# A GpSimd-fed centring on ScalarE and a K projection in two column halves, in an embedding, attention and mixture-of-experts tower

## The chip, the cores and the metric

One core of one Trainium2 chip runs the whole program in one launch. The metric is device time in microseconds, the median of the runs shown; lower is better. Engines are named as in the profile: PE is TensorE (matmul; PEld its weight loads), DVE is VectorE, ACT is ScalarE, POOL is GpSimd, SP is SyncE, which issues most DMAs.

## The reference

2048 token ids out of a vocabulary of 128 go through one layer. Because only 128 different tokens exist, the layer's position-wise parts are the same for equal tokens; attention over the sequence weighs each vocabulary row by how often it occurs.

```
h  = rms_norm(rms_norm(emb[ids]) * norm_weight @ proj.T)
x1 = layernorm(h)
q, k, v = split(x1 @ w_qkv.T + b_qkv)
h  = h + (softmax(q @ k.T / sqrt(512)) @ v) @ w_out.T + b_out
x2 = layernorm(h)
routing = softmax(x2 @ gate_w.T + gate_b) + expert_bias      # top 2 of 8 experts
out = h + sum over e of comb[:, e] * (silu(x2 @ w_gate[e].T) * (x2 @ w_up[e].T)) @ w_down[e].T
```

Everything is float32, 512 wide; an expert has 704 inner columns.

## The kernel before

The kernel works on the 128 vocabulary rows, one on each partition, and at the end copies the rows out to the 2048 positions by matmuls with a one-hot matrix (`gather`, L920). The five engines have hand-written instruction streams that run in the order written; semaphores are the only links between them.

Large products are made at float32 accuracy from three products of a faster format: each operand is split into a high part (a copy on ScalarE that rounds: `qkv_hi` L385, `split_hi` L359, `turned_hi_half` L400) and a low part (the difference, a `tensor_tensor` on VectorE: `qkv_lo` L574, `split_lo` L500, `turned_lo_half` L598). TensorE then sums high x high, low x high and high x low into one PSUM bank.

The stretch around the change, in the order of the data:

- The projected embeddings lie in two half banks, `ps_h` (L764). VectorE takes the moments (L581, L583), then subtracts the mean from each half, `x1` (L586), TensorE transposes the halves (L736), ScalarE and VectorE split them (L402, L601). The scale of the norms is applied later, as a factor on Q, K and V.
- Beside that ScalarE and VectorE split the three weights V, Q, K (L388, L576), in chunks of 128 rows. The first three chunks of V come ahead of x1's transposes on ScalarE.
- The factors of the norms are a power, which GpSimd computes at L346 from what VectorE gives it at L613. Its other arithmetic is at L349 and L351, for the second norm.
- `project(part)` (L781) is twelve matmuls of 512 columns into `ps_gu[:, part]`. V's transposes stand inside Q's products and Q's inside K's. ScalarE scales each result (L392 for V and Q, L425 for K, in halves), TensorE transposes it (L736), VectorE adds the bias (L595, L637).
- `value_out(n, c)` (L806) makes one of eight chunks of V times the output weights. The chunks are strewn between the steps of the attention so that TensorE has work while the others make the softmax: the scores (L821), their maximum (L642), the exponential (L438), its transpose (L826), the count-weighted copy (L645) and the weight sum (L830).
- `attend` (L832) makes the attention's product for half of the columns from `vo`, which ScalarE centres (L431). VectorE turns it into half of `x2` (L652), TensorE transposes that (L736), and both engines split it. Half FIRST is the columns 256 to 511, half LATER the others.
- `first_gate_up_sum` (L845) is the first expert half's product, with the routing columns beside it. Its weight splits and the next unit's stand between the attention's steps on ScalarE (`split_hi`) and VectorE (`split_lo`, L506). The following fifteen halves are `gate_up_chunk` (L874, matmuls at L883), then come the down products (L915) and the gathers (L929).

Of the kernel before, what the change touches and what calls it, by code (L numbers as in the profile page):

```python
# [22 lines left out]
ALU = mybir.AluOpType  # L23
# [13 lines left out]
def tower_program(nc, ids, embT, cols, rows, projT, wqkvT, woT, gate_up, down_left, down_right, out):  # L37
    T = out.shape[0]
    DC = embT.shape[1]
# [27 lines left out]
    with ExitStack() as ctx:  # L67
# [85 lines left out]
        def st(i, n=1):  # L153
            return stat[:, i:i + n]
# [6 lines left out]
        k_scale, k_bias = st(57), st(58, DC)  # L161
        mean, var, s_h, k_x1 = mv[:, 0:1], mv[:, 1:2], scales[:, 0:1], scales[:, 1:2]
# [19 lines left out]
        weight_sum, attn_sum = ps_t[:, 1, P:P + 1], ps_x[:, HW:HW + 1]  # L182
        k_bank = [ps_t[:, 0, 0:HW], ps_x[:, 0:HW]]
# [33 lines left out]
        x1_ready, hb_ready, x1_turned, x1T_hi_ready, x1T_lo_ready = (  # L217
            sem(n) for n in ("x1_ready", "hb_ready", "x1_turned", "x1T_hi_ready", "x1T_lo_ready"))
# [40 lines left out]
        def split_slot_free(eng, u):  # L259

            if u == SPLIT - 1:
                eng.wait_ge(qkv_done, 3)
            if u >= SPLIT:
                eng.wait_ge(unit_done, u - SPLIT + 1)
# [65 lines left out]
        @block.gpsimd  # L330
        def _(pool):
            pool.memset(ident_b[:], 0.0).then_inc(zeroed, 1)
            pool.memset(ident[:], 0.0).then_inc(zeroed, 1)
            pool.wait_ge(zeroed, 2)

            for square, n in ((ident_b, TB), (ident, P)):
                pool.affine_select(out=square[:], in_=square[:], compare_op=ALU.not_equal, fill=1.0,
                                   base=0, pattern=[[-1, n]], channel_multiplier=1).then_inc(consts, 1)
            pool.iota(row_index[:], [[0, 1]], base=0, channel_multiplier=1,
                      allow_small_or_imprecise_dtypes=True).then_inc(consts, 1)  # L340
            pool.memset(exponent[:], -0.5).then_inc(consts, 1)
            pool.memset(ones[:], 1.0).then_inc(consts, 1)

            pool.wait_ge(scale_step, 3)
            pool.wait_ge(consts, 4)
            pool.tensor_tensor(scales, u2, exponent[:], ALU.pow).then_inc(scales_ready, 1)  # L346

            pool.wait_ge(squared, 2)
            pool.tensor_scalar(u3, squares[:, 0:1], squares[:, 1:2], LN_EPS, ALU.add, ALU.add).then_inc(squared, 1)  # L349
            pool.wait_ge(squared, 3)  # L350
            pool.tensor_tensor(k2, u3, exponent[:, 0:1], ALU.pow).then_inc(k2_ready, 1)  # L351
# [3 lines left out]
        def _(act):  # L355
# [42 lines left out]
            qkv_hi(0, wv_in, range(3))  # L398

# [17 lines left out]

            sum_wo(0)
            qkv_scaled(1)
            for c in range(1, DC):  # L420
                sum_wo(c)
            act.wait_ge(k_scale_ready, 1)
            act.wait_ge(qkv_done, 3)
            for n in range(2):
                act.activation(qkv[:, 2, half_cols[n]], ps_gu[:, 2, half_cols[n]], ACT.Copy,  # L425
                               scale=k_scale).then_inc(qkv_ready, 1)
# [72 lines left out]
        def _(dve):  # L499
# [85 lines left out]
            for n in range(2):  # L585
                dve.tensor_scalar(x1[:, half_cols[n]], ps_h[n], mean, None,  # L586
                                  ALU.subtract).then_inc(x1_ready, 1)
# [33 lines left out]
            for n in range(2):  # L621
# [5 lines left out]
                              ALU.subtract).then_inc(gate_split, 1)  # L627
            dve.wait_ge(hb_ready, 2)
# [3 lines left out]
            add_bias(1, ps_gu[:, 1], q_turned, q_ready)  # L632
# [13 lines left out]
            split_lo(0, SPLIT_ORDER[2])  # L646
# [10 lines left out]
            attended_half(FIRST, 1)  # L657
            split_lo(0, SPLIT_ORDER[3])
# [74 lines left out]
        def _(pe):  # L733
# [42 lines left out]
            for n in range(2):  # L776
                pe.wait_ge(x1_ready, n + 1)
                turn(ps_t[:, n], x1[:, half_cols[n]], x1_turned, 2)
            keep_busy(2, ps_gu[:, 2], HW)

            def project(part, between=None):  # L781

                for n, (x, w) in enumerate(((x1T_hi, wqkv_hi), (x1T_lo, wqkv_hi), (x1T_hi, wqkv_lo))):
                    if n == 2 and between:
                        between()
                    for c in range(DC):
                        pe.wait_ge((x1T_hi_ready, x1T_lo_ready, x1T_hi_ready)[n], c // 2 + 1)
                        pe.wait_ge((wqkv_hi_done, wqkv_hi_done, wqkv_lo_done)[n], part * DC + c + 1)
                        ins = pe.matmul(ps_gu[:, part], x[:, c], w[part][:, c], start=(n == 0 and c == 0),  # L789
                                        stop=(n == 2 and c == DC - 1))  # L790
                ins.then_inc(qkv_done, 1)
# [5 lines left out]
            project(0)  # L797
            pe.wait_ge(absent_widened, 1)
            pe.matmul(scores, absent_wide[:], ident[:], start=True, stop=False)
            project(1, between=lambda: turn_part(0, v_turned))  # L800
            project(2, between=lambda: turn_part(1, q_turned))
# [10 lines left out]
            for n in range(2):  # L812
                pe.wait_ge(qkv_ready, 3 + n)
                if n == 1:
                    pe.wait_ge(hb_ready, 2)
                turn(k_bank[n], qkv[:, 2, half_cols[n]], k_turned, 2)
# [11 lines left out]
            value_out(LATER, 1)  # L828
# [11 lines left out]
            attend(FIRST, 1)  # L840
            value_out(LATER, 2)
# [155 lines left out]
```

## Time and profile before

| | |
|---|---|
| median of 3 runs | 144.89 us (144.59 to 145.18) |
| the profiled execution's own time | 145.25 us |
| its span in the profile | 143.5 us |
| PE busy | 135.7 us, 95% of the span |
| DVE busy | 120.7 us, 84% |
| ACT busy | 105.4 us, 73% |
| POOL busy | 3.9 us, 3% |
| TensorE's granted clock | 0.999 of full speed |

The profile is of one execution. A line like L736 is a line of the kernel; where a helper emits an instruction, all its uses have one line. Matmuls are pipelined: the duration of one is longer than the distance to the next, so merged groups (x12 and a time) show what a matmul costs. In timeline rows the first number is the start, the second the time up to the end of the last one merged; brackets give idle time of the engine just before and who ended it.

### The profile page before, as it was taken

The page shows a single profiled execution, that of the slowest core. Times are in us where ns is not written, and L with a number is a line of the kernel's source. Part 1 is how long each engine was busy: PE and PEld are TensorE (multiplying, and loading weights), DVE is VectorE, ACT ScalarE, POOL GpSimd, SP SyncE. Part 2 cuts the span into 40 slices and gives each one's busy share as a digit, 9 for nine tenths or more (in the row PEclk, how much of TensorE's full clock was granted, in tenths as well). Part 3 has the DMA queues.
Part 4 walks back from the last instruction along what each step waited for, and adds up shares of the span by engine and source line. Part 5 has one row for each costly group of instructions (what it writes and reads, how often), then busy time and mean ns, then how long its engine had stood idle before and what let it go on. Part 6 is the DMA issues. An engine that isn't in the chain of part 4 may idle for free.

```text
span 143.5 us, 2524 instructions
## 1 busy us (share of the span) xinstructions
PE 135.7 (95%) x904; PEld 126.8 (88%) x904; DVE 120.7 (84%) x186; ACT 105.4 (73%) x188; POOL 3.9 (3%) x14
## 2 busy tenths in 40 slices
PE   7999999999999999999999999999999999999750
PEld 2896686779999999999999999999999999999650
DVE  2949996889999999989999999999999999622260
ACT  3237977869999888898987788998997689122340
POOL 2000400003000000000000000000000000000000
PEclk9999999999999999999999999999999999999999
DMA  3998999996869899999999899999989900367096
GB/s 101 409 423 357 360 426 432 414 421 292 301 224 358 339 327 371 314 325 389 330 374 330 325 412 320 330 407 378 373 362 339 408 35 0 116 235 249 25 311 237
DMA packets 9595, 44.76 MB, mean 312 GB/s; under 512 B 864, under 2 KB 4976, under 8 KB 6256
## 3 DMA queue, kind: packets, MB, share of 16 engines
q1 hardware_dynamic: 9440, 44.58, 82.0%
q8 instruction: 7, 0.11, 0.3%
q10 hardware_dynamic: 144, 0.02, 0.1%
q14 instruction: 4, 0.03, 0.1%
HBM read 40.41 MB, written 4.19 MB: 311 GB/s over the span
## 4 chain that ended last, share of the span: by engine, by line
PE 89%; ACT 5%; DVE 2%; issue 1%; DVEq 0%; ACTq 0%
PE ps_gu L883 41%; PE ps_acc L915 12%; PE ps_x L915 10%; PE ps_gu L929 3%; PE ps_t L894 3%; PE ps_gu L852 3%; PE ps_acc L743 3%; PE ps_gu L789 3%; PE ps_t L929 2%; ACT interT_hi L388 2%; ACT slot_hi L388 1%; PE ps_x L764 1%; PE ps_acc L764 1%; PE ps_gu L752 1%; PE ps_t L736 1%; PE ps_gu L809 1%
## 5 line engine op out<-in xcount | busy, mean ns | idle before, releaser
L366 ACT ACTIVATE slot_hi<-raw 128x704 fp32r<-128x704 f32 x64 | 46.8, 788 | 0.0
L883 PE MATMUL ps_gu<-slot_hi,x1T_hi 128*128 128x352 f32 x120 | 39.8, 332 | 0.0
L883 PE MATMUL ps_gu<-slot_hi,x1T_lo 128*128 128x352 f32 x120 | 38.8, 324 | 0.0
L883 PE MATMUL ps_gu<-slot_lo,x1T_hi 128*128 128x352 f32 x120 | 38.8, 323 | 0.0
L518 DVE TENSOR_TENSOR slot_lo<-raw,slot_hi 128x1408 fp32r<-128x1408 f32 x24 | 38.2, 1625 | 0.5 <-ACT slot_hi L366 0.4
L510 DVE TENSOR_TENSOR slot_lo<-raw,slot_hi 128x816 fp32r<-128x816 f32 (+3 forms) x32 | 26.0, 886 | 0.0
L368 ACT ACTIVATE slot_hi<-raw 128x816 fp32r<-128x816 f32 (+3 forms) x32 | 22.8, 783 | 1.8 <-PE ps_acc L915 1.0
L883 PEld LDWEIGHTS ps_gu<-slot_hi,x1T_hi 128*128 128x128 f32 x120 | 22.6, 188 | 0.1
L883 PEld LDWEIGHTS ps_gu<-slot_lo,x1T_hi 128*128 128x128 f32 x120 | 22.6, 188 | 0.0
L883 PEld LDWEIGHTS ps_gu<-slot_hi,x1T_lo 128*128 128x128 f32 x120 | 22.6, 188 | 0.0
L506 DVE TENSOR_TENSOR slot_lo<-raw,slot_hi 128x704 fp32r<-128x704 f32 x16 | 13.7, 884 | 0.2 <-ACT slot_hi L366 0.2
L374 ACT ACTIVATE qkv<-ps_gu,stat 128x352 f32<-128x352 f32 x16 | 8.8, 553 | 6.7 <-PE ps_gu L883 6.7
L915 PE MATMUL ps_acc<-slot_hi,interT_hi 128*128 128x272 f32 x44 | 12.9, 292 | 0.0
L915 PE MATMUL ps_acc<-slot_lo,interT_hi 128*128 128x272 f32 x44 | 12.7, 288 | 0.0
L915 PE MATMUL ps_acc<-slot_hi,interT_lo 128*128 128x272 f32 x44 | 12.6, 287 | 0.0
L915 PE MATMUL ps_x<-slot_lo,interT_hi 128*128 128x240 f32 x44 | 12.1, 276 | 0.0
L915 PE MATMUL ps_x<-slot_hi,interT_hi 128*128 128x240 f32 x44 | 12.1, 275 | 0.0
L915 PE MATMUL ps_x<-slot_hi,interT_lo 128*128 128x240 f32 x44 | 12.1, 275 | 0.0
L532 DVE SCALAR_TENSOR_TENSOR qkvT<-qkv,router,ps_gu 128x352 f32<-128x352 f32 x16 | 9.2, 576 | 0.0
L276 DVE COPY raw<-ps_gu 128x272 f32<-128x272 f32 (+2 forms) x9 | 4.3, 483 | 5.2 <-PE ps_gu L929 5.1
L274 ACT ACTIVATE raw<-ps_gu 128x272 f32<-128x272 f32 (+2 forms) x9 | 3.8, 429 | 6.6 <-PE ps_gu L929 6.4
L915 PEld LDWEIGHTS ps_x<-slot_lo,interT_hi 128*128 128x128 f32 x44 | 8.4, 190 | 0.0
(174 smaller groups left out, 222.9 us busy)
## 6 DMA issues: line engine op xcount, KB each, us to landing
raw<-gate_up SPq DMA_DIRECT2D x15, 1408.0 KB, 8.0
raw<-down_left SPq DMA_DIRECT2D x4, 1496.0 KB, 8.0
raw<-down_right SPq DMA_DIRECT2D x4, 1320.0 KB, 6.7
raw<-wqkvT SPq DMA_DIRECT2D x3, 1024.0 KB, 8.8
out<-raw SPq DMA_DIRECT2D x4, 544.0 KB, 3.2
raw<-gate_up SPq DMA_DIRECT2D x2, 704.0 KB, 10.8
raw<-projT SPq DMA_DIRECT2D x2, 512.0 KB, 4.3
wo<-woT SPq DMA_DIRECT2D x1, 1024.0 KB, 13.9
```

The costliest lines, as they stand in the source:

```text
L366: act.activation(gate_part(slot_hi, u)[:, k, :, 0:HALF], gate_raw(u, k), ACT.Copy).then_inc(hi_done, 1)
L368: act.activation(down_part(slot_hi, u, k), down_raw(u, k), ACT.Copy).then_inc(hi_done, 1)
L374: act.activation(silu[:, u % 2], ps_gu[:, 2 * (u % 2), 0:HALF], ACT.Silu, scale=k2).then_inc(silu_done, 1)
L388: act.activation(wqkv_hi[part][:, c], (wv, wq, wk)[part][:, c], ACT.Copy).then_inc(wqkv_hi_done, 1)
L506: dve.tensor_tensor(gate_part(slot_lo, u)[:, k, :, 0:HALF], gate_raw(u, k), gate_part(slot_hi, u)[:, k, :, 0:HALF].bitcast(F32), ALU.subtr ...
L510: dve.tensor_tensor(down_part(slot_lo, u, k), down_raw(u, k), down_part(slot_hi, u, k).bitcast(F32), ALU.subtract).then_inc(lo_done, 1)
L518: dve.tensor_tensor(slot_lo[:, u % SPLIT, 0:GATE_COLS].rearrange("p (c n) -> p c n", n=HALF + EXPERTS)[:, 2 * k:2 * k + 4, 0:HALF], raw[:, ...
L532: dve.scalar_tensor_tensor(out=inter[:, s * HALF:(s + 1) * HALF], in0=silu[:, u % 2], scalar=comb[:, e:e + 1], in1=ps_gu[:, 2 * (u % 2) + ...
L743: pe.matmul(bank[:, 0:n_cols], zeros[:].to_broadcast([P, P]), zeros[:].to_broadcast([P, n_cols]), start=True, stop=True)
L883: ins = pe.matmul(ps_gu[:, 2 * (u % 2) + g, 0:HALF], x[:, c], w[:, c, g, 0:HALF], start=(c == 0 and n == 0), stop=(c == DC - 1 and n == 2))
L915: ins = pe.matmul(acc[n], x[:, pair * CHUNKS + c], w[:, c], start=False, stop=(last and c == b - 1 and m == 2))
L929: ins = pe.matmul(gather_bank[i % GATHER_BANKS][:, k * OUT_COLS[n]:(k + 1) * OUT_COLS[n]], onehot[:, token:token + P], part[:, out_cols[n] ...
```

## The change

ScalarE makes the second half of x1 (an activation with bias), for which GpSimd first makes the negated mean; VectorE makes only the first half. K's projection is made in two column halves of 256, twelve matmuls each, into two banks, `k_part`: bank 2 and bank 0 of `ps_gu`, the latter holding V's transposes before. ScalarE scales the first half while TensorE works on the second, whose last four products come behind the first half's transposes. Two of the sums of the output weights (`sum_wo`) come between K's two scalings. On VectorE Q's bias comes ahead of centring `hb`, and one low split comes behind the first half of x2. On TensorE one `value_out` chunk moves behind the first attention product. `qkv_done` counts to four.

```diff
--- before.py
+++ after.py
@@ -159,6 +159,7 @@
         spare, bn_halves = st(34, 2), st(36, 12)
         hb_sum, hb_mean, h2_mean, squares, minus_rinv = st(48, 2), st(50), st(52), st(54, 2), st(56)
         k_scale, k_bias = st(57), st(58, DC)
+        minus_mean = st(62)
         mean, var, s_h, k_x1 = mv[:, 0:1], mv[:, 1:2], scales[:, 0:1], scales[:, 1:2]
         logits, expd, routing, top, marked, comb = (router[:, i, :] for i in range(6))
 
@@ -180,6 +181,8 @@
         ps_h = [ps_x[:, 0:HW], ps_acc[:, 0:HW]]
         sumsq_wide, sumsq, scores = ps_gu[:, 3, 0:P], ps_gu[:, 3, 0:1], ps_t[:, 1, 0:P]
         weight_sum, attn_sum = ps_t[:, 1, P:P + 1], ps_x[:, HW:HW + 1]
+
+        k_part = [ps_gu[:, 2, 0:HW], ps_gu[:, 0, 0:HW]]
         k_bank = [ps_t[:, 0, 0:HW], ps_x[:, 0:HW]]
         gather_bank = [ps_gu[:, 0], ps_gu[:, 1], ps_gu[:, 2], ps_gu[:, 3], ps_t[:, 0], ps_t[:, 1]]
         GATHER_BANKS = len(gather_bank)
@@ -214,8 +217,9 @@
             sem(n) for n in ("embT_squared", "sumsq_done", "embT_scaled", "projected"))
         moments, c0_ready, scale_step, scales_ready = (
             sem(n) for n in ("moments", "c0_ready", "scale_step", "scales_ready"))
-        x1_ready, hb_ready, x1_turned, x1T_hi_ready, x1T_lo_ready = (
-            sem(n) for n in ("x1_ready", "hb_ready", "x1_turned", "x1T_hi_ready", "x1T_lo_ready"))
+        hb_ready, x1_turned, x1T_hi_ready, x1T_lo_ready = (
+            sem(n) for n in ("hb_ready", "x1_turned", "x1T_hi_ready", "x1T_lo_ready"))
+        x1_half_ready, mean_negated = [sem(f"x1_half_ready{n}") for n in range(2)], sem("mean_negated")
         wqkv_hi_done, wqkv_lo_done = sem("wqkv_hi_done"), sem("wqkv_lo_done")
         gate_split = sem("gate_split")
         qkv_done, qkv_ready, q_turned, k_turned, v_turned, q_ready, k_ready, v_ready = (
@@ -259,7 +263,7 @@
         def split_slot_free(eng, u):
 
             if u == SPLIT - 1:
-                eng.wait_ge(qkv_done, 3)
+                eng.wait_ge(qkv_done, 4)
             if u >= SPLIT:
                 eng.wait_ge(unit_done, u - SPLIT + 1)
 
@@ -341,6 +345,8 @@
             pool.memset(exponent[:], -0.5).then_inc(consts, 1)
             pool.memset(ones[:], 1.0).then_inc(consts, 1)
 
+            pool.wait_ge(moments, 3)
+            pool.tensor_scalar(minus_mean, mean, -1.0, None, ALU.mult).then_inc(mean_negated, 1)
             pool.wait_ge(scale_step, 3)
             pool.wait_ge(consts, 4)
             pool.tensor_tensor(scales, u2, exponent[:], ALU.pow).then_inc(scales_ready, 1)
@@ -396,6 +402,9 @@
             act.wait_ge(consts, 2)
             act.activation(ident_r[:], ident[:], ACT.Copy).then_inc(ident_ready, 1)
             qkv_hi(0, wv_in, range(3))
+            act.wait_ge(mean_negated, 1)
+            act.wait_ge(projected, 2)
+            act.activation(x1[:, half_cols[1]], ps_h[1], ACT.Identity, bias=minus_mean).then_inc(x1_half_ready[1], 1)
 
             def turned_hi_half(dst, n, source, count, ready):
                 act.wait_ge(source, count)
@@ -415,15 +424,18 @@
                 act.wait_ge(wo_in, 16)
                 act.activation(wo[:, c, 0:D], wo[:, c, 0:D], ACT.Copy, accum_out=wo[:, c, D:D + 1]).then_inc(wo_summed, 1)
 
+            def k_scaled(n):
+                act.wait_ge(qkv_done, 3 + n)
+                act.activation(qkv[:, 2, half_cols[n]], k_part[n], ACT.Copy, scale=k_scale).then_inc(qkv_ready, 1)
+
             sum_wo(0)
             qkv_scaled(1)
-            for c in range(1, DC):
-                sum_wo(c)
+            sum_wo(1)
             act.wait_ge(k_scale_ready, 1)
-            act.wait_ge(qkv_done, 3)
-            for n in range(2):
-                act.activation(qkv[:, 2, half_cols[n]], ps_gu[:, 2, half_cols[n]], ACT.Copy,
-                               scale=k_scale).then_inc(qkv_ready, 1)
+            k_scaled(0)
+            sum_wo(2)
+            sum_wo(3)
+            k_scaled(1)
 
             def vo_half(n, count):
                 act.wait_ge(vo_done, count)
@@ -582,9 +594,8 @@
             dve.wait_ge(moments, 2)
             dve.bn_aggr(mv, bn_halves).then_inc(moments, 1)
             dve.wait_ge(moments, 3)
-            for n in range(2):
-                dve.tensor_scalar(x1[:, half_cols[n]], ps_h[n], mean, None,
-                                  ALU.subtract).then_inc(x1_ready, 1)
+            dve.tensor_scalar(x1[:, half_cols[0]], ps_h[0], mean, None,
+                              ALU.subtract).then_inc(x1_half_ready[0], 1)
 
             dve.wait_ge(sumsq_done, 1)
             dve.tensor_scalar(c0, sumsq, RMS_EPS / D, RMS_EPS * RMS_EPS, ALU.mult,
@@ -625,11 +636,11 @@
             dve.tensor_tensor(gate_part(slot_lo, 0)[:, :, 0, HALF:], gate_w,
                               gate_part(slot_hi, 0)[:, :, 0, HALF:].bitcast(F32),
                               ALU.subtract).then_inc(gate_split, 1)
+            add_bias(1, ps_gu[:, 1], q_turned, q_ready)
             dve.wait_ge(hb_ready, 2)
             dve.tensor_scalar(hb_mean, hb_sum[:, 0:1], hb_sum[:, 1:2], 1.0 / D, ALU.add, ALU.mult).then_inc(hb_meaned, 1)
             dve.wait_ge(hb_meaned, 1)
             dve.tensor_scalar(hb[:], hb[:], hb_mean, None, ALU.subtract).then_inc(hb_centred, 1)
-            add_bias(1, ps_gu[:, 1], q_turned, q_ready)
             dve.wait_ge(k_bias_ready, 1)
             for n in range(2):
                 two = slice(2 * n, 2 * n + 2)
@@ -643,7 +654,6 @@
             split_lo(0, SPLIT_ORDER[1])
             dve.wait_ge(prob_turned, 1)
             dve.tensor_scalar(probT[:], ps_t[:, 0, 0:P], count[:], None, ALU.mult).then_inc(probT_ready, 1)
-            split_lo(0, SPLIT_ORDER[2])
             dve.wait_ge(weighed, 1)
             dve.reciprocal(rinv, weight_sum).then_inc(softmax_step, 1)
 
@@ -655,6 +665,7 @@
             dve.wait_ge(hb_centred, 1)
             dve.wait_ge(softmax_step, 2)
             attended_half(FIRST, 1)
+            split_lo(0, SPLIT_ORDER[2])
             split_lo(0, SPLIT_ORDER[3])
             turned_lo_half(x2T_lo, x2T_hi, FIRST, x2T_hi_ready, 1, x2T_lo_ready)
             split_lo(1, 0)
@@ -774,19 +785,19 @@
             ins.then_inc(sumsq_done, 1)
             keep_busy(3, ps_gu[:, 2], HW)
             for n in range(2):
-                pe.wait_ge(x1_ready, n + 1)
+                pe.wait_ge(x1_half_ready[n], 1)
                 turn(ps_t[:, n], x1[:, half_cols[n]], x1_turned, 2)
             keep_busy(2, ps_gu[:, 2], HW)
 
-            def project(part, between=None):
+            def project(part, dst, cols, between=(None, None, None)):
 
                 for n, (x, w) in enumerate(((x1T_hi, wqkv_hi), (x1T_lo, wqkv_hi), (x1T_hi, wqkv_lo))):
-                    if n == 2 and between:
-                        between()
+                    if between[n]:
+                        between[n]()
                     for c in range(DC):
                         pe.wait_ge((x1T_hi_ready, x1T_lo_ready, x1T_hi_ready)[n], c // 2 + 1)
                         pe.wait_ge((wqkv_hi_done, wqkv_hi_done, wqkv_lo_done)[n], part * DC + c + 1)
-                        ins = pe.matmul(ps_gu[:, part], x[:, c], w[part][:, c], start=(n == 0 and c == 0),
+                        ins = pe.matmul(dst, x[:, c], w[part][:, c, cols], start=(n == 0 and c == 0),
                                         stop=(n == 2 and c == DC - 1))
                 ins.then_inc(qkv_done, 1)
 
@@ -794,11 +805,21 @@
                 pe.wait_ge(qkv_ready, part + 1)
                 turn(ps_gu[:, part], qkv[:, part], done)
 
-            project(0)
+            def turn_k(n):
+                pe.wait_ge(qkv_ready, 3 + n)
+                if n == 1:
+                    pe.wait_ge(hb_ready, 2)
+                turn(k_bank[n], qkv[:, 2, half_cols[n]], k_turned, 2)
+
+            every = slice(0, D)
+            project(0, ps_gu[:, 0], every)
             pe.wait_ge(absent_widened, 1)
             pe.matmul(scores, absent_wide[:], ident[:], start=True, stop=False)
-            project(1, between=lambda: turn_part(0, v_turned))
-            project(2, between=lambda: turn_part(1, q_turned))
+            project(1, ps_gu[:, 1], every, between=(None, None, lambda: turn_part(0, v_turned)))
+            project(2, k_part[0], half_cols[0])
+            turn_part(1, q_turned)
+            pe.wait_ge(v_ready, 1)
+            project(2, k_part[1], half_cols[1], between=(None, None, lambda: turn_k(0)))
 
             pe.wait_ge(wo_in, 16)
             pe.wait_ge(v_ready, 1)
@@ -809,11 +830,7 @@
                 return pe.matmul(vo_bank[n], qkvT[:, 0, c], wo[:, c, wide_cols[n]], start=(c == 0), stop=(c == DC - 1))
 
             value_out(FIRST, 0)
-            for n in range(2):
-                pe.wait_ge(qkv_ready, 3 + n)
-                if n == 1:
-                    pe.wait_ge(hb_ready, 2)
-                turn(k_bank[n], qkv[:, 2, half_cols[n]], k_turned, 2)
+            turn_k(1)
             value_out(FIRST, 1)
             pe.wait_ge(q_ready, 1)
             for c in range(DC):
@@ -825,7 +842,6 @@
             pe.wait_ge(exp_ready, 1)
             pe.transpose(ps_t[:, 0, 0:P], prob[:], ident[:]).then_inc(prob_turned, 1)
             value_out(LATER, 0)
-            value_out(LATER, 1)
             pe.wait_ge(probT_ready, 1)
             pe.matmul(weight_sum, probT[:], ones[:], start=True, stop=True).then_inc(weighed, 1)
 
@@ -838,6 +854,7 @@
                 turn(ps_t[:, n], x2[:, half_cols[n]], x2_turned, 2)
 
             attend(FIRST, 1)
+            value_out(LATER, 1)
             value_out(LATER, 2)
             turn_x2(FIRST, 1)
             value_out(LATER, 3).then_inc(vo_done, 1)
```

## Rows read from the trace of the kernel before

**Rows 1.** Stretches: us, busy (instructions) of PE, PEld, DVE, ACT, POOL; PEclk, DMA share, GB/s.
```profile
12.25:35.00 22.75, 21.91 (x113) 17.14 (x112) 20.23 (x43) 19.40 (x44) 2.83 (x3) 1.00 0.97 396
35.00:98.00 63.00, 63.00 (x407) 62.56 (x406) 62.20 (x74) 56.27 (x93) 0.00 (x0) 1.00 0.91 337
```

**Rows 2.** Timeline of TensorE, V's transposes.
```profile
17.91 0.66 PE L736 MATMUL ps_gu<-ident,qkv 128*128 128x128 f32 x4 [0.27 <-ACT qkv L392]
```

**Rows 3.** Timeline of VectorE, x1, the weight splits, the steps to the norm factors.
```profile
10.80 0.48 DVE L586 TENSOR_SCALAR x<-ps_x,stat 128x256 f32<-128x256 f32 x1
11.20 0.48 DVE L586 TENSOR_SCALAR x<-ps_acc,stat 128x256 f32<-128x256 f32 x1
...
11.66 1.22 DVE L576 TENSOR_TENSOR interT_lo<-raw,interT_hi 128x1024 fp32r<-128x1024 f32 x1
...
15.09 0.21 DVE L613 TENSOR_SCALAR stat<-stat 128x1 f32<-128x1 f32 x1
15.22 2.35 DVE L576 TENSOR_TENSOR interT_lo<-raw,interT_hi 128x1024 fp32r<-128x1024 f32 x2
...
31.93 0.88 DVE L506 TENSOR_TENSOR slot_lo<-raw,slot_hi 128x704 fp32r<-128x704 f32 x1
```

**Rows 4.** Timeline of ScalarE: weight splits, x1's transpose, a sum of output weights, an activation with bias.
```profile
9.40 1.67 ACT L388 ACTIVATE interT_hi<-raw 128x512 fp32r<-128x512 f32 x3 [4.67 <-DMA raw<-wqkvT]
11.82 0.78 ACT L402 ACTIVATE x1T_hi<-ps_t 128x256 fp32r<-128x256 f32 x2 [0.75 <-PE ps_t L736]
...
21.35 0.62 ACT L416 ACTIVATE wo<-wo 128x512 f32<-128x512 f32 x1
...
26.75 0.47 ACT L431 ACTIVATE vo<-ps_gu,vo 128x256 f32<-128x256 f32 x1
```

**Rows 5.** Timeline of GpSimd behind its setup.
```profile
15.39 1.62 POOL L346 TENSOR_TENSOR stat<-stat,exponent 128x2 f32<-128x2 f32 x1 [13.57 <-DVE stat L613]
32.34 0.64 POOL L349 TENSOR_SCALAR stat<-stat 128x1 f32<-128x1 f32 x1 [15.33 <-ACT qkv L450]
33.06 0.57 POOL L351 TENSOR_TENSOR stat<-stat,exponent 128x1 f32<-128x1 f32 x1
```

**Rows 6.** The chain that ended last: start, us, what.
```profile
18.56 2.78 PE ps_gu L789 x12
...
101.67 13.14 PE ps_acc L915 x105
...
129.94 3.71 PE ps_x L915 x33
```

**Rows 7.** Timeline of TensorE from K's last products to x2.
```profile
22.55 0.59 PE L809 MATMUL ps_gu<-wo,qkvT 128*128 128x257 f32 x2
23.34 0.44 PE L736 MATMUL ps_t<-ident,qkv 128*128 128x128 f32 x2 [0.19 <-ACT qkv L425]
...
23.98 0.60 PE L809 MATMUL ps_gu<-wo,qkvT 128*128 128x257 f32 x2
24.45 1.13 PE L821 MATMUL ps_t<-qkvT 128*128 128x128 f32 x8
...
27.54 0.68 PE L834 MATMUL ps_x<-vo,probT 128*128 128x257 f32 x2
...
28.89 0.44 PE L736 MATMUL ps_t<-ident,x 128*128 128x128 f32 x2 [0.24 <-DVE x L652]
...
31.75 0.44 PE L736 MATMUL ps_t<-ident,x 128*128 128x128 f32 x2
```

**Rows 8.** Timeline of VectorE: x2's halves, a split of x2, three weight splits.
```profile
28.35 0.48 DVE L652 SCALAR_TENSOR_TENSOR x<-ps_x,stat,hb 128x256 f32<-128x256 f32 x1 [0.39 <-PE ps_x L834]
...
29.78 0.42 DVE L601 TENSOR_TENSOR x1T_lo<-ps_t,x1T_hi 128x256 fp32r<-128x256 f32 x1
...
31.21 0.48 DVE L652 SCALAR_TENSOR_TENSOR x<-ps_gu,stat,hb 128x256 f32<-128x256 f32 x1 [0.21 <-PE ps_gu L834]
...
38.11 2.49 DVE L506 TENSOR_TENSOR slot_lo<-raw,slot_hi 128x704 fp32r<-128x704 f32 x3
```

## The prediction

> **What bounds the kernel now.** I read the busy shares by stretch first. From 35 to 98 us TensorE is busy without a gap, 63.00 of 63.00 us [rows 1], so the long expert part is paid in matmuls that the change leaves alone. What the change can move is the point at which that part begins, and all of it shifts behind that point. In the 22.75 us ahead of that it stands idle for 0.84 us in all (22.75 - 21.91) [rows 1], and the trace names where: 0.27 us before the transposes of V, which wait for ScalarE [rows 2], 0.19 us before K's and 0.24 us before those of x2's first half [rows 7]. Only the last two lie where K and the attention tail are reordered, 0.43 us or 0.3% of the time; records of matmuls overlap, so a little more waiting is hidden in them. The granted clock is 1.00 in both stretches [rows 1], the upper of its two levels (2.4 GHz), and nothing here leaves TensorE idle for long in the likeliest case.
>
> **x1 by halves on two engines.** VectorE loses one of two subtractions at L586; the instruction behind it then starts 0.40 us sooner (11.20 against 10.80 in [rows 3]). That relieves VectorE, but TensorE's gap at 17.91 is ended by ScalarE, which splits the projection weights without pause ahead of it [rows 2]. So I cost VectorE's relief at nothing: the cover is ScalarE's queue. Sooner low parts also free the weight buffers sooner, so SP issues the expert loads sooner by the same 0.4 us; nobody on TensorE's path waits for those loads, and I cost that at nothing too.
>
> ScalarE gains one activation with a bias, 0.47 us by the same shape at L431 [rows 4], and waits for a new GpSimd instruction. Queued behind it are both copies of x1's transpose (L402) and nine weight splits, then V's scaling, for which TensorE waits. ScalarE is idle from 11.07 (9.40 + 1.67) to 11.82 [rows 4], so there is room, if the bias comes in time. The mean is there just before 10.80, where its first reader starts [rows 3]; at L346 GpSimd began at 15.39, 0.09 us after its input was there (L613, 15.09 + 0.21) [rows 3, 5], so it starts at about 10.87. Its price: the only multiply-like one before is L349 with 0.64 us, from 32.34 to 32.98, and VectorE's split that began at 31.93 ended at 32.81 [rows 5, 3]. If that split held it up, only 0.17 us is its own. So 0.17 to 0.64; I take 0.35, between them, since the affected row is the 0.64 one and part of it looks like waiting. Then the bias is ready at 11.22, ScalarE runs from 11.26 to 11.73, where VectorE's second half ended at 11.68 (11.20 + 0.48). The second half comes **0.05 us later**, not sooner, and ScalarE's whole queue with it. The ends are -0.05 us (ready at 11.04, ScalarE free at 11.07, and TensorE's first pair of transposes in the way) and +0.33 us (ready at 11.51, done at 12.01).
>
> **K by column halves.** Twelve products of 512 columns took 2.78 us. A matmul of 256 columns isn't in the rows with these operands; 272 columns take 13.14 / 105 = 0.125 us and 240 take 3.71 / 33 = 0.112 [rows 6], so about 0.119, and 24 of them 2.85: +0.07. Removed are waits. From 22.55 to 23.34 TensorE does one chunk of the value-output product (0.47, from 23.98 to 24.45) and waits 0.32 for K's first half to be scaled; from 23.34 to 23.98, 0.64 us, it makes four transposes and waits for the second half [rows 7]. A transpose is worth 0.11: four from a standing start take 0.66 [rows 2], two take 0.44 [rows 7]. So 0.64 - 0.44 = 0.20 is the second wait. Afterwards the first half is scaled while TensorE multiplies the second, but the last product, one value-output chunk, the second half's scaling and its transposes still follow each other in that order. So the 0.32 stays, now for the second half, and the 0.20 goes: -0.20 + 0.07 = **-0.13 us**. Bounds: both waits gone, -0.45; none gone and the turns between the products costing 0.05, +0.12. Of the moved work, two sums of the output weights, 0.62 us each [rows 4], now stand between K's two scalings on ScalarE: from about 21.4 to 22.7, done before K's second half is (22.55 plus the transposes and the 0.07, about 23.0). The wait of TensorE for the biased V before it writes its bank again costs nothing: that addition is ahead of everything else that VectorE does after the splits. The bias of Q moves ahead of centring the residual; neither is waited for at that time.
>
> **The attention tail.** One value-output chunk moves behind the attention's first product, and one low split of VectorE (L506) moves behind its first result. Before, the product at L834 began at 27.54 [rows 7], though its values were ready at 26.75 + 0.47 = 27.22 [rows 4]. Now it can start at 27.27: 0.27 us sooner, and so can x2's first half, at 28.08 instead of 28.35 [rows 8]; TensorE's gap ahead of 28.89 [rows 7] goes. But VectorE now has one split more between x2's two halves. Its instructions start 0.08 us before the end of the one ahead: three splits in 2.49 us with 0.88 for the last make 0.805 each, 0.48 counts as 0.40 and 0.42 as 0.34 [rows 8]. So 28.08 + 0.40 + 2 x 0.805 + 0.34 + 0.805 = 31.24 for the second half, where it began at 31.21 before, after an idle of 0.21 [rows 8]. TensorE turns that half next, at 31.75 before [rows 7], and has no other work. So the gain is **given back: +0.03 us**. What is late next is VectorE, where it was TensorE.
>
> **The sum:** +0.05 - 0.13 + 0.03 = -0.05 us. The durations are the profiled execution's, which took 145.25 us (span 143.5) and so 0.36 us more than the median of the runs; the difference hardly depends on that, and I set it against the median: 144.89 - 0.05 = **144.8 us**. Its own range, by the bounds: -0.05 - 0.45 + 0.03 = -0.47 to +0.33 + 0.12 + 0.03 = +0.48, or 144.4 to 145.4.
>
> **Rival 1: GpSimd is held up by VectorE (slower).** The power at L346 took 1.62 us, the same operation at L351 0.57 [rows 5]. The long one starts at 15.39 under a split of VectorE with two inputs in SBUF, begun at 15.22, and ends 0.57 us after that split's end at 16.44 (two in the row last 2.35; one takes 1.22, as at 11.66) [rows 3]. L349 fits as well. In the new kernel VectorE's first weight split follows at about 11.26 (11.66 - 0.40), right behind the small addition. If GpSimd has not read its input by then, it waits to about 12.4 and the bias comes near 12.6, so x1's second half ends at about 13.05 where it was 11.68: +1.3 us at worst, +1.0 if GpSimd gets through at the split's end with the shorter price of 0.17. With the other terms (-0.13 + 0.03), +0.9 to +1.2: **145.9 us**. The point that decides is whether GpSimd holds its input before 11.26; it should start 0.4 us before, which speaks against this rival. The Trainium skill says the same of the mechanism (SBUF — State Buffer, Who interferes with whom: a VectorE instruction with two SBUF inputs and a GpSimd one that reads SBUF exclude each other, and whoever starts first goes on). By that rule GpSimd, started first, is safe here, and the trace agrees with the blocking order at 15.39. If instead the 1.62 us was a first call, the price is similar, about +0.9; against that, L349 was the first of its kind and took 0.64.
>
> **Rival 2: the attention gain lands (faster).** If the later chain is bound by TensorE, not by VectorE (shorter spacing of the splits than I took, or the second half's attention product late anyway), the 0.24 to 0.27 stays, and K may give more than 0.13. -0.25 - 0.20 + 0.05 = -0.40: **144.5 us**. For it: VectorE's surplus over before is only 0.03 on my numbers, and the whole sum is small terms. Against: 31.24 is a plain sum of busy time with no wait in it.
>
> **Rival 3: the change does not do what it says.** "Beside" holds only if GpSimd is quick; at its 0.64 us ScalarE's half ends at 12.01, after VectorE would have ended both. With K's gain, +0.33 - 0.13 + 0.03 = +0.23: **145.1 us**.
>
> **How the numbers follow.** Forecast 0.50, rival 1 0.14, rival 2 0.22, rival 3 0.14. About 0.5%, or 0.72 us, is what a measurement of this kernel can tell from no change. Forecast and rival 3 lie within it. Of rival 2 I give 0.07 to gains over 0.72, which need every gap and more; of rival 1 nearly all lies beyond, 0.13. Faster 0.07, same 0.80, slower 0.13. The range runs from 144.1, below rival 2, to 145.9, the nearer price of rival 1; it leaves out the dearer half of rival 1 and the extreme gains, less than 2 in 10 together.
>
> **What would show it.** Right: the GpSimd multiply ends by 11.3 and ScalarE's half by 11.8; V's transposes start within 0.1 us of 17.91; scores (L821 before) within 0.2 us of 24.45; L834 near 27.3, x2's first half near 28.1, its second near 31.2 with VectorE never idle between; the first unit's L883 within 0.2 us of its old start. Wrong: a GpSimd instruction of over 1 us at 10.9 with ScalarE idle to 12.5 (rival 1); x2's second half well before 31.0 (rival 2).

## The result and the profile after

The changed kernel took 145.9 us, the median of 12 runs (144.96 to 146.10), against 145.0 us of the kernel before (12 runs, 144.58 to 145.59): a ratio of 1.0049, 95% interval 1.0032 to 1.0066, so it is about 0.7 us slower by the ratio and 0.9 us by the medians. The forecast was 144.8 us, 0.05 us below the kernel before. The profiled execution took 145.14 us with a span of 143.3 us. It is one of three short ones; the other nine took 145.85 to 146.10. Two later timings of the same kernel gave 1.0012 (0.9988 to 1.0037) and 1.0030 (1.0012 to 1.0047), each with medians 0.4 us apart.

The page of the kernel after: the span, TensorE's busy time, and the shares of the chain that ended last. Before, DMA had no share in that chain.

```profile
span 143.3 us, 2562 instructions
...
PE 135.2 (94%) x916; PEld 127.2 (89%) x916; DVE 120.3 (84%) x185; ACT 105.8 (74%) x189; POOL 4.2 (3%) x15
...
PE 80%; ACT 6%; DMA 5%; DVE 3%; issue 1%; SPq 1%; DVEq 0%
```

ScalarE's timeline after, answering to [rows 4]:

```profile
9.26 1.67 ACT L394 ACTIVATE interT_hi<-raw 128x512 fp32r<-128x512 f32 x3 [4.44 <-DMA raw<-wqkvT]
10.83 0.46 ACT L407 ACTIVATE x<-ps_acc,stat 128x256 f32<-128x256 f32 x1
11.19 0.38 ACT L411 ACTIVATE x1T_hi<-ps_t 128x256 fp32r<-128x256 f32 x1
11.81 0.39 ACT L411 ACTIVATE x1T_hi<-ps_t 128x256 fp32r<-128x256 f32 x1 [0.24 <-PE ps_t L747]
12.09 2.70 ACT L394 ACTIVATE interT_hi<-raw 128x512 fp32r<-128x512 f32 x5
14.70 2.18 ACT L394 ACTIVATE slot_hi<-raw 128x512 fp32r<-128x512 f32 x4
16.79 0.67 ACT L398 ACTIVATE qkv<-ps_gu,stat 128x512 f32<-128x512 f32 x1
```

GpSimd's timeline after, answering to [rows 5]:

```profile
10.23 0.24 POOL L349 TENSOR_SCALAR stat<-stat 128x1 f32<-128x1 f32 x1 [8.41 <-DVE stat L595]
14.76 1.64 POOL L352 TENSOR_TENSOR stat<-stat,exponent 128x2 f32<-128x2 f32 x1 [4.29 <-DVE stat L624]
```

VectorE's timeline after, answering to [rows 3] and [rows 8]:

```profile
10.17 0.48 DVE L597 TENSOR_SCALAR x<-ps_x,stat 128x256 f32<-128x256 f32 x1
...
10.64 1.22 DVE L588 TENSOR_TENSOR interT_lo<-raw,interT_hi 128x1024 fp32r<-128x1024 f32 x1
...
27.97 0.48 DVE L662 SCALAR_TENSOR_TENSOR x<-ps_x,stat,hb 128x256 f32<-128x256 f32 x1 [0.88 <-PE ps_x L850]
28.37 1.68 DVE L518 TENSOR_TENSOR slot_lo<-raw,slot_hi 128x704 fp32r<-128x704 f32 x2
29.97 0.42 DVE L612 TENSOR_TENSOR x1T_lo<-ps_t,x1T_hi 128x256 fp32r<-128x256 f32 x1
30.30 0.88 DVE L518 TENSOR_TENSOR slot_lo<-raw,slot_hi 128x704 fp32r<-128x704 f32 x1
31.10 0.47 DVE L662 SCALAR_TENSOR_TENSOR x<-ps_gu,stat,hb 128x256 f32<-128x256 f32 x1
```

TensorE's timeline after, answering to [rows 2] and [rows 7]:

```profile
17.51 0.66 PE L747 MATMUL ps_gu<-ident,qkv 128*128 128x128 f32 x4 [0.28 <-ACT qkv L398]
...
22.44 0.59 PE L830 MATMUL ps_gu<-wo,qkvT 128*128 128x257 f32 x2
23.17 0.44 PE L747 MATMUL ps_x<-ident,qkv 128*128 128x128 f32 x2
...
23.88 1.05 PE L838 MATMUL ps_t<-qkvT 128*128 128x128 f32 x8
...
26.74 0.68 PE L850 MATMUL ps_x<-vo,probT 128*128 128x257 f32 x2
...
28.51 0.44 PE L747 MATMUL ps_t<-ident,x 128*128 128x128 f32 x2 [0.23 <-DVE x L662]
...
31.63 0.44 PE L747 MATMUL ps_t<-ident,x 128*128 128x128 f32 x2 [0.19 <-DVE x L662]
```

Two things are to be seen. The three weight splits begin when V's weights land and ScalarE goes from the third straight to its half of x1: there is no idle time there, where [rows 4] had 0.75 us, and the bias had been ready since 10.47. And x2's first half begins 1.23 us after its attention product's start (26.74 to 27.97), where it was 0.81 us before (27.54 to 28.35, [rows 7, 8]). The piece is in the chain of waits:

```profile
27.43 0.03 issue
27.46 0.05 DVEq L661
27.51 0.46 issue
27.97 0.48 DVE x L662
```

VectorE has its signal at 27.51 and starts its instruction 0.46 us later, with nothing that the profile shows to wait for.

**How to compare such traces.** An execution's start varies more than the change is worth: the mean came at 10.77 before and at 10.14 after, behind a projection (L764 before) that began at 6.22 and at 5.80, ahead of everything that was changed. So absolute times say little, and distances between milestones, worked out from the start columns, say much. The table has all fifteen traces by kind. "Lead" is from the landing of V's weights (the first split's start) to the mean (the end of VectorE's aggregate, L583 before). The last column is from V's transposes to the first product of the second expert half (the first group of 24 in the chain). Behind that point the rest, up to the start of the chain's last piece, took 103.54 to 103.57 us in all but one (later_first, below).

| kernel, traces | lead | landing to V's transposes | V's transposes to scores | scores to x2's first, second half | V's transposes to second expert half |
|---|---|---|---|---|---|
| before | 1.37 | 8.51 | 6.54 | 3.90, 6.76 | 16.97 |
| before again (base_a) | 0.44 | 7.73 | 6.53 | 3.90, 6.78 | 16.99 |
| changed (3) | 0.43 to 0.88 | 8.25 | 6.37 | 4.09, 7.22 | 17.25 to 17.27 |
| changed, pad behind (pad_late) | 0.22 | 8.25 | 6.36 | 4.08, 7.23 | 17.26 |
| changed, pad ahead (2) | 0.21, 0.62 | 8.25 | 6.37 | 3.68, 6.82 | 16.84, 16.86 |
| neg_on_dve | 0.26 | 8.25 | 6.36 | 3.67, 6.81 | 16.84 |
| two_ahead | 1.02 | 8.60 | 6.36 | 4.08, 7.22 | 17.24 |
| x1_only | 0.26 | 8.25 | 6.51 | 3.90, 6.78 | 16.96 |
| k_tail | 0.25 | 7.76 | 6.37 | 3.68, 6.81 | 16.85 |
| later_first | 0.87 | 8.00 | 6.36 | 3.68, 6.54 | 16.56 |
| k_only | 0.84 | 7.98 | 6.37 | 3.83, 6.69 | 16.73 |
| act_dummy | 0.25 | 7.92 | 6.52 | 3.90, 6.76 | 16.96 |

### The profile page after: what moved, and what is told of

Read it like the earlier page. It is cut to its first block, busy times and chain, and to the rows that moved or that the text cites. A ratio compares the mean times of both kernels' runs of the same rounds, so it can differ in the third digit from the quotient of the medians.

```text
span 143.3 us, 2562 instructions
## 1 busy us (share of the span) xinstructions
PE 135.2 (94%) x916; PEld 127.2 (89%) x916; DVE 120.3 (84%) x185; ACT 105.8 (74%) x189; POOL 4.2 (3%) x15
## 4 chain that ended last, share of the span: by engine, by line
PE 80%; ACT 6%; DMA 5%; DVE 3%; issue 1%; SPq 1%; DVEq 0%
PE ps_gu L900 41%; PE ps_acc L932 12%; PE ps_x L932 10%; DMA raw<-wqkvT 5%; PE ps_gu L946 3%; PE ps_t L911 3%; ACT interT_hi L394 3%; PE ps_gu L800 3%; PE ps_gu L869 2%; PE ps_t L946 2%; DVE slot_lo L518 2%; ACT slot_hi L394 1%; PE ps_gu L830 1%; PE ps_t L747 1%; PE ps_gu L747 1%
## 5 line engine op out<-in xcount | busy, mean ns | idle before, releaser
L932 PEld LDWEIGHTS ps_x<-slot_hi,interT_lo 128*128 128x128 f32 x44 | 8.4, 190 | 0.0
```

The costliest lines, as they stand in the source:

```text
L932: ins = pe.matmul(acc[n], x[:, pair * CHUNKS + c], w[:, c], start=False, stop=(last and c == b - 1 and m == 2))
```

## The experiments

First the changed kernel again, each of its two parts alone, and the negation on another engine.

**again**: the changed kernel, unaltered.

> The changed kernel once more, unaltered. Its twelve times fall into two groups, three of 144.96 to 145.23 us and nine of 145.85 to 146.10, and its trace is one of the short ones. Theory A (GpSimd's negation is held up by VectorE's weight split in most executions), theory B (ScalarE's half of x1 stands behind the weight splits and so behind the landing of V's weights) and theory C (something in K's halves or the attention tail) all expect two groups again, some 0.8 us apart, ratio about 1.005. If the trace is a long one: A expects a GpSimd instruction of over 1 us at about 10.9; B a GpSimd one of 0.24 us and ScalarE's x1 later than 0.3 us after it, with the V splits ending late; C neither, with the loss behind 18 us.

Ratio 1.0012 (0.9988 to 1.0037). The twelve times ran evenly from 144.99 to 145.91: no two groups, so all three theories missed that, and why the first twelve times fell into two groups isn't shown. The trace, of an execution of 145.89 us, has a GpSimd negation of 0.24 us: A falls. Its landing came at 10.02 and its half of x1 at 11.59, right behind the splits, as B says, and it has the 0.46 us in front of x2's first half too. What makes this execution longer than the first is the landing alone: the time less the landing is 135.88 us in the first trace (145.14 - 9.26), 135.87 here (145.89 - 10.02) and 135.90 in again2 (145.83 - 9.93).

**k_tail**: without the x1 part.

```diff
-            pool.wait_ge(moments, 3)
-            pool.tensor_scalar(minus_mean, mean, -1.0, None, ALU.mult).then_inc(mean_negated, 1)
-            act.wait_ge(mean_negated, 1)
-            act.wait_ge(projected, 2)
-            act.activation(x1[:, half_cols[1]], ps_h[1], ACT.Identity, bias=minus_mean)...
-            dve.tensor_scalar(x1[:, half_cols[0]], ps_h[0], mean, None, ALU.subtract)...
+            for n in range(2):
+                dve.tensor_scalar(x1[:, half_cols[n]], ps_h[n], mean, None, ALU.subtract)...
```

> Only K's halves, Q's bias moved ahead and the moved attention steps; x1 as before, both halves on VectorE, no GpSimd negation. A and B: no long group any more, a ratio of 0.997 to 1.000 (K's 0.1 to 0.2 us gain and little from the tail). C: the two groups stay, ratio about 1.005.

0.9989 (0.9964 to 1.0015), 144.31 to 145.72 us: the slowdown goes when the x1 part is taken out. The 0.42 us at x2's first half went as well, which no theory had said, so this ratio alone doesn't tell the two apart:

```profile
27.81 0.03 issue
27.84 0.05 DVEq L657
27.89 0.04 issue
27.94 0.48 DVE x L658
```

**x1_only**: the kernel before with the x1 part.

> The kernel before with only x1's second half on ScalarE, fed by GpSimd's negation. A and B: slower, ratio 1.004 to 1.008, with two groups of times. C: within 0.2 us of before, ratio 0.999 to 1.002.

1.0022 (0.9999 to 1.0044), less than A and B said. In the trace the whole loss is ahead of V's transposes (8.25 us), everything behind is as before (16.96 against 16.97 and 16.99), and there is no 0.42 us.

**neg_on_dve**: the changed kernel, negation on VectorE.

```diff
-            pool.wait_ge(moments, 3)
-            pool.tensor_scalar(minus_mean, mean, -1.0, None, ALU.mult).then_inc(mean_negated, 1)
+            dve.tensor_scalar(minus_mean, mean, -1.0, None, ALU.mult).then_inc(mean_negated, 1)
             dve.tensor_scalar(x1[:, half_cols[0]], ps_h[0], mean, None,
```

> The changed kernel with the negated mean made by VectorE (one more tiny instruction ahead of its half of x1) in place of GpSimd. A: the long group goes, ratio 0.998 to 1.001. B and C: the long group stays, ratio about 1.005.

1.0019 (0.9998 to 1.0041), between the theories; this kernel has also lost the 0.42 us (3.67 us in the table), so its ratio isn't that of the x1 part with the stall. The front decides: 8.25 us again without GpSimd, so GpSimd costs nothing and B stands. ScalarE's timeline has the same sequence: three splits from 9.96, its half of x1 at 11.54, the transposed halves at 11.89 and 12.52, the second after 0.26 us of waiting for TensorE.

So far only the kernels with exactly one VectorE instruction fewer than k_tail, and the new tail, had the 0.42 us. The next four ask about that and about ScalarE's queue.

**pad_early** and **pad_late**: the changed kernel with one tiny instruction more, `dve.memset(st(63), 0.0)`, ahead of the weight splits or behind x2's first half.

> The changed kernel with one tiny VectorE memset more, ahead of the weight splits. In both traces of the changed kernel x2's first half starts 0.55 us after its attention product ends, in all traces of kernels with one VectorE instruction more or another order 0.13 us. Theory S (the 0.42 us is tied to where that instruction stands in VectorE's instruction stream): gone, from the scores' start to x2's first half 3.67 us in place of 4.09. Rival G (it comes of GpSimd's negation or of ScalarE's half of x1): it stays, 4.09.

> The control: the same memset behind x2's first half. S and G: the 0.42 us stays, scores to x2's first half 4.09 us. If it goes, it is neither the position nor the GpSimd instruction, but something that varies by build.

The chain at x2's first half, pad_early and then pad_late:

```profile
28.35 0.05 DVEq L662
28.40 0.05 issue
28.45 0.48 DVE x L663
```

```profile
28.00 0.05 DVEq L661
28.05 0.46 issue
28.51 0.48 DVE x L662
```

Both as theory S said (3.68 and 4.08 us from the scores): the stall hangs on the instruction's place in VectorE's stream. The single times, 145.68 and 145.70 us, don't tell them apart. VectorE waits for TensorE just ahead of that instruction (0.48 us in pad_early), so the traces don't say whether the stall is gone there or has moved one instruction up and is hidden in that wait.

**two_ahead**: ScalarE's half of x1 behind two splits.

```diff
-            qkv_hi(0, wv_in, range(3))
+            qkv_hi(0, wv_in, range(2))
...
-            qkv_hi(0, wv_in, range(3, DC))
+            qkv_hi(0, wv_in, range(2, DC))
```

> The changed kernel with x1's second half on ScalarE behind two of V's weight splits, not three. Theory L (ScalarE is full from the landing of V's weights to V's scaling, so that its half of x1 is paid in full wherever it stands): from the first split's start to V's scaling 7.53 us becomes 7.3 (only the idle 0.24 between x1's two transposed halves goes), against 7.04 with x1 on VectorE; ratio 1.001 to 1.004. Rival O (only its place behind the third split costs): 7.04, ratio 0.999.

1.0052 (1.0029 to 1.0076): rival O falls, and the ratio lies above L's 1.001 to 1.004 as well. L's 7.3 us wasn't met either, because here V's weights landed 1.02 us ahead of the mean and ScalarE waited twice, 0.23 us for the bias and 0.21 us for the transposes; landing to scaling was 7.88 us. From the mean to V's transposes it took 7.58 us, against 7.13 and 7.14 in the three traces of kernels with x1 on VectorE in which ScalarE waited behind the third split (before, k_only and later_first).

**later_first**: k_tail with one VectorE split behind x2's second half and the next behind that half's low part. The cut is against k_tail.

```diff
-            split_lo(1, 0)
             attended_half(LATER, 2)
...
-            split_lo(1, 1)
+            split_lo(1, 0)
             turned_lo_half(x2T_lo, x2T_hi, LATER, x2T_hi_ready, 2, x2T_lo_ready)
+            split_lo(1, 1)
```

> K's halves and the moved attention steps with x1 on VectorE, and VectorE's split of the next unit's first chunk moved behind x2's second half. Theory D (in the new tail VectorE's own work sets x2's second half): from the scores' start to x2's second half 6.81 us becomes 6.5, the first unit starts 0.25 to 0.3 us sooner than without the move, ratio to before 0.997. Rival T (TensorE sets it): no move, 6.8 us.

Theory D's distance came out (6.54 us, and 16.56 in place of 16.85), its ratio didn't: 1.0012 (0.9996 to 1.0028). Of the 0.29 us, 0.21 are given back at once: the rest took 103.76 us. Who waited, and the chain:

```profile
PEld ps_t L907 <- DVE qkvT L539: 0.3, 1, 0.3
```

```profile
34.39 3.88 PE ps_gu L896 x24
38.26 0.03 issue
38.29 0.44 PE ps_t L907 x2
```

TensorE now reaches the transposes of the first gated product before VectorE has made it, behind the routing. Of this kernel's 0.29 us in the attention 0.08 are left; that more haste there would buy as little is argued from this one trace. By the milestones the kernel should still be 0.2 us faster than the one before (16.56 + 103.76 against 16.97 + 103.55), a ratio of 0.9986, which lies below the measured interval; that isn't explained.

Then the changed kernel, its pad, K alone and no change at all, on one chip. **again2** is the changed kernel, **pad_early_timed** is pad_early.

> The changed kernel, unaltered, timed beside the next three on one chip. From the traces so far, where V's weights land within about 0.6 us ahead of the mean: +0.49 us for x1's half on ScalarE, +0.42 us for the stall of VectorE, -0.17 us for K, +0.05 us for the tail, together +0.8 us, ratio 1.005; where they land sooner, less. I expect 1.004 to 1.006. If it is 1.002 or less, the sum claims more than the times show.

1.0030 (1.0012 to 1.0047), below what I expected; the sum claims more than this timing shows.

> The changed kernel with the tiny memset that takes VectorE's 0.42 us stall away. Theory S: 0.3 to 0.4 us below the unaltered one beside it, ratio to before 1.002 to 1.003. Rival G or a stall that only moves elsewhere: as the unaltered one.

1.0019 (1.0000 to 1.0038), 0.11 us below again2 in the median. The trace has lost the stall once more (3.68 us), but in time the difference isn't clear: the intervals overlap widely. With the landing taken off, the profiled executions show it: 135.49 us (145.68 - 10.19), against 135.90 in again2.

**k_only**: k_tail with the attention tail of before.

```diff
             value_out(LATER, 0)
+            value_out(LATER, 1)
             pe.wait_ge(probT_ready, 1)
...
             attend(FIRST, 1)
-            value_out(LATER, 1)
...
+            split_lo(0, SPLIT_ORDER[2])
             dve.wait_ge(weighed, 1)
...
             attended_half(FIRST, 1)
-            split_lo(0, SPLIT_ORDER[2])
```

> Only K's halves and Q's bias moved ahead; x1 on VectorE and the attention tail as before. In the trace: V's transposes to the scores 6.37 us (before 6.54), the scores to x2's second half 6.76 us as before (6.81 with the moved tail). By the sum of terms -0.17 us, ratio 0.9988, hardly to be told from 1; a ratio over 1.001 would say that K's halves cost something the front's milestones don't show.

144.87 us against 145.17, ratio **0.9983** (0.9969 to 0.9997): about 0.25 us faster than the kernel before, just clear of no change, and 0.7 us below the changed kernel beside it (145.58). The trace has 16.73 us against 16.97 and 16.99; of the 0.25 us, 0.17 come before the scores and 0.08 behind them, and the second part I hadn't expected: in the chain the eight products of the scores take 0.89 us, where they took 1.01 before; why isn't known. Against k_only the moved tail costs 0.12 us (16.85).

**base_a**: the kernel before, unaltered.

> The kernel before under a label of its own: what the comparison gives for no change (ratio within 0.999 to 1.001), and a second trace of it. The theory of ScalarE's queue expects that x1's transposed halves start on ScalarE right behind the third weight split, without the 0.75 us of idle time, if V's weights land less than 0.6 us ahead of the mean; from the landing to V's scaling then 7.04 us. If the idle time of 0.75 us is there again with a late landing, the theory falls.

1.0003 (0.9987 to 1.0019). The landing to V's scaling is 7.01 us, for 7.04 expected. ScalarE in this second trace of the kernel before:

```profile
10.08 1.67 ACT L388 ACTIVATE interT_hi<-raw 128x512 fp32r<-128x512 f32 x3 [5.33 <-DMA raw<-wqkvT]
11.66 0.69 ACT L402 ACTIVATE x1T_hi<-ps_t 128x256 fp32r<-128x256 f32 x2
12.24 2.70 ACT L388 ACTIVATE interT_hi<-raw 128x512 fp32r<-128x512 f32 x5
14.99 2.19 ACT L388 ACTIVATE slot_hi<-raw 128x512 fp32r<-128x512 f32 x4
```

The idle 0.75 us of [rows 4] isn't there. Beside 12.24 + 2.70, the next split starts at 14.99: ScalarE waits some 0.15 us for the next weights, K's, five splits' distance being 2.75 us against 2.61 after. The chain shows it too:

```profile
3.51 11.45 DMA raw<-wqkvT
14.97 0.02 issue
14.99 0.40 ACT slot_hi L388
```

So here, and in k_tail (five splits' distance 2.84 us, 12.23 to 15.07), it is the landing of K's weights that sets V's transposes, 2.82 us behind it; without x1's half ScalarE had this little room left.

**act_dummy**: the kernel before with load alone. (ScalarE also waits at its start for the constant that serves as bias; V's weights land late here, at 10.56.)

```diff
             qkv_hi(0, wv_in, range(3))
+            act.activation(qkv[:, 0, half_cols[0]], wv[:, 0, 0:HW], ACT.Identity, bias=ones[:])...
```

> The kernel before with one activation more on ScalarE, same form and size as its half of x1 but from SBUF, whose result nobody reads, behind V's third weight split; x1 stays on VectorE. From the landing of V's weights to V's transposes it was 7.73 us with a late landing before, 8.25 us in eight traces with x1's half there. Theory L (ScalarE is full in that stretch, its busy time is what is paid): 8.1 us, that is 0.35 to 0.4 us more, if the landing is less than 0.9 us ahead of the mean; the other 0.15 is the wait for TensorE between the two halves. Rival P (what is paid is that x1's half comes later to TensorE, not ScalarE's time): 7.75 us.

```profile
12.14 0.49 ACT L401 ACTIVATE qkv<-raw,ones 128x256 f32<-128x256 f32 x1
12.54 0.63 ACT L405 ACTIVATE x1T_hi<-ps_t 128x256 fp32r<-128x256 f32 x2
13.07 2.71 ACT L389 ACTIVATE interT_hi<-raw 128x512 fp32r<-128x512 f32 x5
15.67 2.19 ACT L389 ACTIVATE slot_hi<-raw 128x512 fp32r<-128x512 f32 x4
```

7.92 us in one trace, between L's 8.1 and P's 7.75. On ScalarE the load is paid as L said: from the third split to the fourth 0.93 us (12.14 to 13.07) against 0.58 in base_a (11.66 to 12.24), +0.35. But base_a had 0.15 us of waiting behind that, and it is gone here (2.60 us for the five), so 0.19 arrive. In the changed kernel the same distance is 1.26 us (10.83 to 12.09), +0.68: 0.36 for the half of x1, some 0.3 for its transposes' turn on TensorE, with ScalarE waiting 0.24 of it; less the 0.15, about the +0.52 of the table. So both are paid, load and waiting, and P alone is wrong.

## Why the prediction was wrong

- **"ScalarE is idle from 11.07 to 11.82, so there is room": the step that failed.** The idle time was the profiled execution's. Its V weights landed 1.37 us ahead of the mean, the largest lead of the fifteen traces in the table, the others having 0.21 to 1.02. With a small lead ScalarE is busy from the landing to V's scaling but for the wait for K's weights (some 0.15 us in base_a), and what is put on it beyond that is paid: landing to V's transposes 8.25 us in all eight traces with its half of x1 behind three splits, against 7.73 and 7.76 with x1 on VectorE and a small lead, +0.5 us where I had +0.05 (bounds -0.05 to +0.33). I had named ScalarE's queue as the bound and then took one gap in it for granted. The wait for TensorE between the two transposed halves (0.24 us) had no term either. Where the lead is large, less is lost: in the changed kernel's first trace, with a lead of 0.88 us, V's transposes come 7.37 us behind the mean (17.51 - 10.14), against 7.14 where x1 is on VectorE and the mean is what comes last: 0.23 us. As an estimate, the step would have held in the execution it was read from: in two_ahead, where ScalarE waited for the bias, it is back at the weight splits 1.65 us behind the mean (11.98 - 10.33), and in the kernel before it was 1.72 (12.49 - 10.77). No trace of the changed kernel has such a lead, so that is argued and not shown.
- **GpSimd (rival 1)** was no matter. The negation took 0.24 us in each of the eight traces that have it on GpSimd, inside my 0.17 to 0.64; it ended at 10.47, ahead of VectorE's first split at 10.64, so the two never met. The power was long again, 1.64 us from 14.76 under a split from 14.59. That agrees with the rule of the Trainium skill that I cited (SBUF — State Buffer, Who interferes with whom): whoever starts first goes on. The result had rival 1's sign and, by chance, its 145.9 us, but not its mechanism.
- **K**: the mechanism held, the term was a little mis-sized. One value-output chunk and a wait of 0.26 us (23.17 - 22.44 - 0.47) still stand ahead of the second half's transposes, for 0.32 before, and the second wait is gone. -0.13 predicted; to the scores it is -0.17 (6.54 to 6.37), and k_only has -0.25 in the trace and about that in the times.
- **The attention tail**: +0.03 predicted. VectorE's own work sets x2's second half in k_tail (6.81 us, 6.54 with one split moved), as forecast. The attention product starts 2.86 us behind the scores in place of 3.09, but 3.01 in k_only without the move, so the move gives 0.15 of my 0.27. Measured against k_only the tail costs +0.12.
- **Missing altogether**: VectorE's stall of 0.42 us. It isn't in the trace of before at that place, and the sum had no term for it. Rival 2's gain, had it come, would have been eaten by it. What stalls VectorE, beyond the place in the stream, is open.
- **The sum by the traces**, with a lead of 0.4 us: +0.52 (front) - 0.16 (to the scores, against base_a) + 0.41 (the stall, 7.22 - 6.81) + 0.03 (x2's second half in k_tail against base_a, 6.81 - 6.78) = +0.8 us. The three timings say +0.7, +0.2 and +0.4 us of 145 by the ratios, +0.9, +0.4 and +0.4 by the medians. A part of that spread is the lead, which differs by execution. An estimate: let V's transposes come 8.25 us behind the landing in the changed kernel, and in the one before at the later of 7.73 behind the landing and 7.14 behind the mean; over the leads of the fifteen traces the front then costs 0.4 us in the mean, not 0.52, and the sum is +0.7 us. How the leads were distributed in the timed runs isn't known, and what is left between that and the times stays open.

## What to carry to other kernels

An engine's gap in one profiled execution is room only if what ends it comes late in other executions too: if it lies between a DMA's landing and a computed value, look at how the two vary, with a second trace if there is one, before work is put there. Cost moved work by the engine that is full in the worst of these orders, not by the one that is relieved. And when a trace is compared with another, use distances between milestones: here they repeated within 0.02 us, where the times of one kernel spread over 1 us, and taking the change apart found a version (K's halves alone) that beats both.

## What was not expected of the hardware

VectorE started an instruction 0.46 us after its last signal in each trace in which it stood at one place of its stream, and 0.04 or 0.05 us after it with one tiny instruction more ahead of it. Adding the instruction behind it changed nothing. In the profile's records x2's first half has 50 instructions of VectorE ahead of it in the five traces with the stall, and 51 or 52 in the ten others. The Trainium skill says of instruction fetch that a sequencer streams its instructions in blocks and that the cost of crossing one is mostly hidden (Runtime: NRT & Kernel Launch, Instruction fetch mechanics); whether such a crossing is what shows here, no run tells.
